# The first late query half moved into the turns, the bias transpose apart from the weights, and the scores ahead of both maxima in even turns with a lump

### What does this kernel compute?

```python
def attention(x):                       # B, N, D = 4, 1024, 128; H, hd = 16, 8
    qkv = layernorm(x) @ qkv_w.T + qkv_b
    q, k, v = split into heads
    q = q * cos + rotate_half(q) * sin  # the same for k
    attn = softmax(q @ k.T * hd ** -0.5)
    return merge(attn @ v) @ proj_w.T + proj_b

def experts(x):                         # E = 8
    z = layernorm(x)
    onehot = one_hot(argmax(z @ gate_w.T))
    return z + sum over e of onehot[e] * (z @ expert_w[e].T)

x = x + attention(x)
x = x + experts(x)
```

### Which lines change?

The weights' transpose no longer waits for the bias DMA: the biases get a turn of their own in the ring of double banks ("biases"), after the transposes of the tokens. The late query projection leaves the prologue; its two parts go to turns 1 and 3, each with one bank and one copy by ScalarE. The stack loads of the late queries are issued from turn 21 on, one a turn, and counted on a semaphore of their own. In every even turn that has a lump, the score matmuls stand ahead of the two maxima instead of behind them, and both maxima wait until both of their banks are free.

```diff
@@ -46,6 +46,7 @@
 T_VALUES0, T_EXPERTS0, T_TAIL0 = (3, 5, 7, 9), (15, 17), 18
 T_LATE_HIGH, T_LATE_MIDDLE = (3, 9), (4, 11)
 T_FIRST_K1, T_FIRST_Q1 = 6, 13
+T_LATE_Q, T_LATE_QK = T_ROWS + 2, (1, 3)
 T_PV = LAG + 4
 T_OUT = LAG + 19
 Q_VALUES = LAG - 6
@@ -99,13 +100,15 @@
         yield "table", n, 0
     yield "xt", 0, 0
     yield "xt", 0, 1
+    yield "biases",
     yield "late qk", 1
     for n in range(2):
         yield "table", n, 1
-    yield "late qk", 0
     for a in range(2):
         yield "first q", 0, a
     for t in range(END):
+        if t in T_LATE_QK:
+            yield "late qk", 0, T_LATE_QK.index(t)
         if t == T_FIRST_Q1:
             for a in range(2):
                 yield "first q", 1, a
...
...
@@ -341,7 +344,11 @@
             if qk:
                 eng.dma_start(k_st[rows, b % 2, :, :], split_sb[heads, 1, K_PARTS[r], :]).then_inc(s_stack[b % 2], 16)
             else:
-                eng.dma_start(q_st[rows, b % 2, half, :, :], split_sb[heads, 0, Q_PARTS[r], half * HALF:(half + 1) * HALF]).then_inc(s_stack[b % 2], 16)
+                eng.dma_start(q_st[rows, b % 2, half, :, :], split_sb[heads, 0, Q_PARTS[r], half * HALF:(half + 1) * HALF]).then_inc(s_stack[b % 2] if b or not half else s_stack0, 16)
+
+        def stacked(b):
+
+            return 16 * (LOADS * (b // 2 + 1) - (EACH if b % 2 == 0 else 0))
 
         def place_ones(eng, par):
             for j in range(PAIR):
@@ -353,8 +360,9 @@
             load_x0(sp, 0)
             sp.dma_start(w_nat[:, :, :], qkv_w.rearrange("(c p) d -> p c d", p=P)).then_inc(s_wqkv, 16)
             load_x0(sp, 1)
-            sp.dma_start(b_cols[:, :], qkv_b[0:2 * D].rearrange("(c p) -> p c", p=P), allow_slow_non_contiguous=True).then_inc(s_wqkv, 16)
-            sp.wait_ge(s_wqkv, 32)
+            sp.dma_start(b_cols[:, :], qkv_b[0:2 * D].rearrange("(c p) -> p c", p=P), allow_slow_non_contiguous=True).then_inc(s_bqk, 16)
+            sp.wait_ge(s_wqkv, 16)
+            sp.wait_ge(s_bqk, 16)
             sp.wait_ge(s_x0[0], 32)
             sp.wait_ge(s_x0[1], 32)
             sp.wait_ge(s_ones, 1)
@@ -443,7 +451,11 @@
                                     sp.dma_start(rc[to:to + ROW_TILE // 2, qk, 1, :], rc[of:of + ROW_TILE // 2, qk, 0, :]).then_inc(s_turned[qk], 16)
 
                 for b in range(B):
-                    for at in [t - turn_of("stack", b)] if b else [2 * t, 2 * t + 1]:
+                    if b == 0:
+                        now = [2 * t, 2 * t + 1] if t < EACH else [2 * EACH + t - T_LATE_Q] if t >= T_LATE_Q else []
+                    else:
+                        now = [t - turn_of("stack", b)]
+                    for at in now:
                         if not 0 <= at < LOADS:
                             continue
                         if b == 0 and at in (EACH, 2 * EACH):
@@ -502,7 +514,7 @@
             pool.wait_ge(s_lo0, 2)
             for n, qk in enumerate((1, 0)):
                 cols = slice(HALF, N)
-                pool.wait_ge(s_sfree, S_AT["late qk", qk] + 1)
+                pool.wait_ge(s_sfree, S_AT[("late qk", 1) if qk else ("late qk", 0, 1)] + 1)
                 for a, table in ((0, cos_t), (1, sin_t)):
                     nc.gpsimd.tensor_tensor(rc1[:, qk, a, :], rc1[:, qk, a, :], table[:, cols], ALU.mult).then_inc(s_prod1, 1)
                 pool.wait_ge(s_prod1, 2 * n + 2)
@@ -538,7 +550,9 @@
                 i, cols = (b - 1) * 4 + n, slice(f * HALF, (f + 1) * HALF)
                 pool.wait_ge(s_rope, i + 1)
                 if n == 0:
-                    pool.wait_ge(s_stack[(b - 1) % 2], 16 * LOADS * ((b - 1) // 2 + 1))
+                    pool.wait_ge(s_stack[(b - 1) % 2], stacked(b - 1))
+                    if b == 1:
+                        pool.wait_ge(s_stack0, 16 * EACH)
                 rope, res = rc[:, qk, 0, :], rc[:, qk, 1, :]
                 high, middle, low = [split_sb[:, qk, part, cols] for part in range(SPLITS)]
                 nc.gpsimd.tensor_copy(high, rope).then_inc(s_hi, 1)
@@ -685,8 +699,7 @@
                 nc.scalar.activation(v_nat[:, b % 2, 2 * n:2 * n + 2, :].rearrange("p t d -> p (t d)"), src[:, 0:2 * P], ACT.Copy).then_inc(s_sfree, 1)
 
             src = filled_with("weights")
-            nc.scalar.activation(w_t[:, :, :].rearrange("p c d -> p (c d)"), src[:, 0:5 * P], ACT.Copy)
-            nc.scalar.activation(b_qk[:, :, :].rearrange("p a b -> p (a b)"), src[:, 5 * P:5 * P + 4], ACT.Copy).then_inc(s_sfree, 1)
+            nc.scalar.activation(w_t[:, :, :].rearrange("p c d -> p (c d)"), src[:, 0:5 * P], ACT.Copy).then_inc(s_sfree, 1)
 
             def table_half(half):
                 for n, table in enumerate((cos_t, sin_t)):
@@ -697,6 +710,9 @@
             table_half(0)
             xt_copy(0, 0, UT)
             xt_copy(0, 1, UT)
+            src = filled_with("biases",)
+            nc.scalar.activation(b_qk[:, :, :].rearrange("p a b -> p (a b)"), src[:, 0:4], ACT.Copy).then_inc(s_sfree, 1)
+
             def high_first(n, qk):
                 act.wait_ge(s_rope0, n + 1)
                 nc.scalar.activation(split_sb[:, qk, 0, 0:HALF], rc[:, qk, 0, :], ACT.Copy).then_inc(s_hi0, 1)
@@ -705,10 +721,11 @@
                 act.wait_ge(s_res0, n + 1)
                 nc.scalar.activation(split_sb[:, qk, 1, 0:HALF], rc[:, qk, 1, :], ACT.Copy).then_inc(s_mid0, 1)
 
-            def late_qk(qk):
-                src = filled_with("late qk", qk)
+            def late_k():
+                src = filled_with("late qk", 1)
+                act.wait_ge(s_sfree, S_AT["biases",] + 1)
                 for a in range(2):
-                    ins = nc.scalar.activation(rc1[:, qk, a, :], src[:, a * HALF:(a + 1) * HALF], ACT.Identity, bias=b_qk[:, a, qk:qk + 1])
+                    ins = nc.scalar.activation(rc1[:, 1, a, :], src[:, a * HALF:(a + 1) * HALF], ACT.Identity, bias=b_qk[:, a, 1:2])
                 ins.then_inc(s_sfree, 1)
 
             def first_q(f):
@@ -717,12 +734,11 @@
                     nc.scalar.activation(q_st[:, 1, f, a, :], src[:, 0:HALF], ACT.Copy).then_inc(s_sfree, 1)
 
             high_first(0, 1)
-            late_qk(1)
+            late_k()
             high_first(1, 0)
             middle_first(0, 1)
             middle_first(1, 0)
             table_half(1)
-            late_qk(0)
             first_q(0)
             for t in range(END):
                 hq = due(t, T_OUT, TURNS, HALVES)
@@ -739,6 +755,10 @@
                             act.dma_start(a_raw[:, g % 2, i * BLOCK:(i + 1) * BLOCK],
                                           o_sb[i * CG:i * CG + HD, g % 2, :, :].rearrange("o h (c r) -> o (h c) r", r=BLOCK)).then_inc(t_araw[g % 2], 16)
 
+                if t in T_LATE_QK:
+                    a = T_LATE_QK.index(t)
+                    src = filled_with("late qk", 0, a)
+                    nc.scalar.activation(rc1[:, 0, a, :], src[:, 0:HALF], ACT.Identity, bias=b_qk[:, a, 0:1]).then_inc(s_sfree, 1)
                 for n, qk in enumerate((1, 0)):
                     if t == T_LATE_HIGH[n]:
                         act.wait_ge(s_rope1, n + 1)
@@ -840,7 +860,7 @@
                     c = f * UT + t
                     ins = nc.vector.tensor_scalar(xn[:, f, t, :], x_sb[:, c, :], mv[:, c, 0:1], rstd[:, c:c + 1], ALU.subtract, ALU.mult)
                 ins.then_inc(s_xn, 1)
-            dve.wait_ge(s_sfree, S_AT["weights",] + 1)
+            dve.wait_ge(s_sfree, S_AT["biases",] + 1)
             for n, qk in enumerate((1, 0)):
                 for a, table in ((0, cos_t), (1, sin_t)):
                     src = filled_with("qk", qk, a)
@@ -978,15 +998,12 @@
                     ins = mm(to[:, t * P:(t + 1) * P], xn_t[:, c * P:(c + 1) * P], w_t[:, 4, :], start=True, stop=True)
                 ins.then_inc(s_sfull, 1)
 
-            pe.wait_ge(s_wqkv, 32)
+            pe.wait_ge(s_wqkv, 16)
             pe.wait_ge(s_idp, 1)
             to = fill_s("weights")
             for qk in range(2):
                 mm(to[:, qk * 2 * P:(qk + 1) * 2 * P], w_nat[:, qk, :], id_perm[:, :, :].rearrange("p a f -> p (a f)"), start=True, stop=True)
-            mm(to[:, 4 * P:5 * P], w_nat[:, 2, :], ident, start=True, stop=True)
-            for a in range(2):
-                ins = mm(to[:, 5 * P + 2 * a:5 * P + 2 * a + 2], id_perm[:, a, :], b_cols[:, :], start=True, stop=True)
-            ins.then_inc(s_sfull, 1)
+            mm(to[:, 4 * P:5 * P], w_nat[:, 2, :], ident, start=True, stop=True).then_inc(s_sfull, 1)
 
             def table_half(half):
                 for n in range(2):
@@ -998,17 +1015,22 @@
             table_half(0)
             tokens_t(0, 0, UT)
             tokens_t(0, 1, UT)
+            to = fill_s("biases",)
+            pe.wait_ge(s_bqk, 16)
+            for a in range(2):
+                ins = mm(to[:, 2 * a:2 * a + 2], id_perm[:, a, :], b_cols[:, :], start=True, stop=True)
+            ins.then_inc(s_sfull, 1)
             pe.wait_ge(s_sfree, S_AT["weights",] + 1)
```

(65 more changed lines are left out.)

### What does the profiler show before the change?

One profiled execution on the slowest core, in us unless ns is written; L12 is line 12 of the kernel. 1 busy time (PEld: TensorE's weight loads), 2 busy tenths in 40 slices (PEclk: granted clock), 3 DMA queues, 4 the chain that ended last, 5 costly groups with the idle time before them and its releaser, 6 DMA issues.

```text
span 837.0 us, 14471 instructions
## 1 busy us (share of the span) xinstructions
PE 775.1 (93%) x4972; PEld 259.4 (31%) x4972; DVE 697.8 (83%) x1322; ACT 604.3 (72%) x797; POOL 388.1 (46%) x531
## 2 busy tenths in 40 slices
PE   6886999999999999989999999999999999999975
PEld 3221222223233333323233333323233323333324
DVE  3686788999988989999988989998999999999303
ACT  2312778777788778878788778787787878787861
POOL 5324554235565547255566557242524242424352
PEclk9755999999999999999999999999999999999997
DMA  4253201453101211463101011453201010100110
GB/s 109 40 65 52 52 15 34 52 96 53 46 22 49 56 30 39 60 97 49 50 17 53 28 36 39 58 95 47 53 3 47 8 40 16 30 26 27 35 39 13
DMA packets 49624, 37.18 MB, mean 44 GB/s; under 512 B 20632, under 2 KB 42912, under 8 KB 49552
## 3 DMA queue, kind: packets, MB, share of 16 engines
q1 hardware_dynamic: 48634, 35.77, 21.7%
q10 hardware_dynamic: 918, 0.49, 0.3%
HBM read 15.16 MB, written 2.40 MB: 21 GB/s over the span
## 4 chain that ended last, share of the span: by engine, by line
PE 76%; DVE 12%; ACT 4%; issue 3%; DMA 2%; POOL 1%; SPq 1%; DVEq 0%; ACTq 0%; POOLq 0%
PE ps_o L1175 26%; PE ps_m L1055 18%; PE ps_s L1140 14%; DVE mx L940 9%; PE ps_s L1123 8%; ACT prob L811 3%; PE ps_s L1098 2%; DMA q_st<-ms_t 2%; PE ps_s L978 1%; PE ps_s L1106 1%; PE ps_m L1183 1%; ACT rc L779 1%; PE ps_s L970 1%; PE ps_s L1005 1%; PE ps_s L1113 1%
## 5 line engine op out<-in xcount | busy, mean ns | idle before, releaser
L940 DVE TENSOR_REDUCE mx<-ps_m 128x1 f32<-128x512 f32 x1024 | 638.6, 682 | 67.6 <-PE ps_m L1055 67.1
L811 ACT ACTIVATE prob<-ps_s 128x1024 f32<-128x1024 f32 x512 | 504.1, 1022 | 51.0 <-PE ps_s L1140 36.4
L1055 PE MATMUL ps_m<-k_st,q_st 48*128 48x512 bf16 x1024 | 255.2, 393 | 26.9 <-DVE mx L940 25.9
L1175 PE MATMUL ps_o<-prob,v_ring 128*32 128x512 f32 x2048 | 273.0, 605 | 0.1
L1140 PE MATMUL ps_s<-q_st,k_st 51*128 51x512 bf16 x1024 | 222.3, 385 | 13.7 <-DMA q_st<-ms_t 7.6
L1055 PEld LDWEIGHTS ps_m<-k_st,q_st 48*128 48x128 bf16 x1024 | 73.2, 94 | 317.9 <-DVE mx L940 280.3
L650 POOL TENSOR_TENSOR zm<-z_t,oh_bc 128x1024 f32<-128x1024 f32 x30 | 86.3, 2899 | 19.4 <-DMA oh_bc<-max_rows 19.4
L1123 PE MATMUL ps_s<-ew_t,zm 128*128 128x128 f32 x480 | 86.4, 306 | 4.0 <-POOL zm L650 4.0
L658 POOL TENSOR_TENSOR x<-x,e_sb 128x256 f32<-128x256 f32 x45 | 32.7, 727 | 113.9 <-ACT e_sb L797 111.6
L797 ACT ACTIVATE e_sb<-ps_s 128x128 f32<-128x128 f32 x120 | 33.2, 277 | 71.5 <-PE ps_s L1123 70.0
L1123 PEld LDWEIGHTS ps_s<-ew_t,zm 128*128 128x128 f32 x480 | 65.0, 197 | 34.1 <-issue 20.5
(11 more groups left out here) (130 smaller groups left out, 470.8 us busy)
## 6 DMA issues: line engine op xcount, KB each, us to landing
oh_bc<-max_rows SPq DMA_DIRECT2D x15, 512.0 KB, 3.8
q_st<-split_sb SPq DMA_DIRECT2D x96, 64.0 KB
k_st<-split_sb SPq DMA_DIRECT2D x48, 128.0 KB
rc<-rc SPq DMA_DIRECT2D x48, 64.0 KB, 2.0
xres<-in_L_attn_x SPq DMA_DIRECT2D x32, 64.0 KB, 2.3
out<-x SPq DMA_DIRECT2D x31, 64.0 KB, 2.1
a_raw<-o_sb SPq DMA_DIRECT2D x60, 32.0 KB
a_rden<-rden_t SPq DMA_DIRECT2D x15, 128.0 KB
```

The lines of the kernel that those rows point to most:

```text
L811: nc.scalar.activation(prob[:, s % SLOTS, :, :].rearrange("p a q -> p (a q)"), src[:, :], ACT.Exp, scale=SCALE).then_inc(s_sfree, 1)
L940: nc.vector.tensor_reduce(mx[:, hq % 2, j, a, tile, half_k:half_k + 1], src[:, :], AX.X, ALU.max).then_inc(s_mfree, 1)
L1055: mm(to[:, :], q_st[rows, par, half, 2 * hg + a, tile * P:(tile + 1) * P], k_st[rows, par, 2 * hg + a, half_k * HALF:(half_k + 1) * HALF], ...
L1175: ins = mm(ps_o[i * CG:(i + 1) * CG, :], v_ring[:, g % 2, tile, i, :], prob[:, (v + i // 2) % SLOTS, i % 2, :], start=tile == 0, stop=tile ...
```

### How fast was the old version?

| what | us |
|---|---|
| median of 3 runs (835.37 to 839.44) | 837.54 |
| profiled execution, its own time | 838.88 |
| its span in the trace | 837.0 |
| TensorE busy (matmuls) | 775.1 (93%) |
| VectorE busy | 697.8 (83%) |
| ScalarE busy | 604.3 (72%) |
| 1024 reduces of VectorE | 638.6 (0.62 each) |
| 512 exponentials of ScalarE | 504.1 (1.02 mean of one) |
| a pair of turns without other work, 408.11 to 410.81 | 2.70 |
| copy of an expert result by ScalarE | 0.28 |
| weights' load, issue to landing | 4.2 |
| first matmul, released by the bias DMA | at 7.15 |
| first maxima of turn 0 | at 33.36 |

### Faster or slower?

The kernel now needs 0.79% more time.

The kernel after takes 843.94 us (median of 5 runs, 843.52 to 848.38), the kernel before 837.54: ratio 1.0079, 95% interval 1.0057 to 1.0101. It is slower by 0.8%, where 820 us were forecast.

A forecast was written before the change was run, and what follows sets the result against it. From the first lump on, one TensorE stream sets the starts of maxima, scores and lumps, and VectorE can only reduce what stands in three banks. 837.5 - 14 (pairs without work) - 3.5 (start) = 820 us, range 808 to 834.

The forecast's parts named there:

- The step that failed: Pairs of turns with experts (0.64 us): TensorE itself is the limit, the same matmuls only change places; no change forecast.
- The strongest way to the other side: Pairs with experts: TensorE stands 0.3 us for ScalarE's copy in 120 pairs, 36 us more, 856 us; slower had chance 0.07.
- The gain in pairs without work: Pairs of turns without other work: even scores leave the chain, 2.70 to 2.5 us, some 70 pairs, 14 us less.
- The start: Ahead of the loop: earlier weights and the moved late query projection save 3.5 us together, part paid back in turns 1 and 3.
- the 0.7 us set down for the weights: Ahead of the loop: the weights no longer wait for the bias DMA, estimated to save 0.7 us.

The follow-up runs named there:

- the first batch's changes alone: The kernel after with the scores behind both maxima again in all turns, keeping the earlier weights' transpose and the moved late queries: 830.97 us, ratio to before 0.9928.

### Why was the prediction wrong?

**The main cause.** The kernel took 843.94 us instead of the forecast 820 because in every even turn with a lump the scores were moved ahead of two maxima that had covered a wait. The double banks are two, so the even scores use the bank that the odd turn's extra work has just filled, and ScalarE must have read it. Before, odd scores and both even maxima ran meanwhile (by their starts each pair of matmuls takes 0.22 us), and ScalarE's copy of 0.28 us ended 0.06 us before the even scores came. After, only the odd scores run meanwhile. The even scores still start 0.44 us behind them, 0.05 us after the copy's end, and the two maxima, which could have filled that time, come another 0.23 us later. Pairs of turns with experts went from 2.68 to 2.87 us, and the 165 pairs with work of that kind lost 31.6 us; that is more than the 18.6 us of the pairs without work and the 7.9 us of the start together (in the traces 837.0 + 31.6 - 18.6 - 7.9 = 842.1).

Two runs show it. With the scores ahead only where the odd turn had no such work, the kernel took 820.91 us instead of 843.94, and most of those pairs were back at 2.68. With the copy cut from 278 to 171 ns (one of its 128 columns, the others left out) and all of TensorE's work left as it was, the even scores started 0.32 us behind the odd ones, again 0.05 us after the copy's end; the pairs fell to between 2.76 and 2.81 and the kernel to 836.11.

TensorE takes its matmuls in the order of the program. The Trainium skill says so in "TensorE: Matmul & The Clock Gate", section "The mechanism": "strict FIFO, no reordering". The trace agrees: in a pair with experts the two maxima start at 717.78 us, behind scores that start at 717.55, and without their common wait for both banks they came no earlier (pairs with experts took 2.87 us either way). The wait itself can't simply be dropped: the Trainium skill, in "PSUM — Partial Sum Buffer", section "PSUM bank collisions raise a hardware error", says that the chip doesn't arbitrate when TensorE writes a bank while another engine reads it. No run here shows that.

**The step that failed.** The prediction said of the pairs with experts that TensorE itself is the limit and that the same matmuls only change places there. It summed the matmuls and left the wait that their order covered at zero. The order was the slack: the copy lets the even scores start 0.44 us after the odd scores, two groups of matmuls of 0.22 us stood there, and moving the maxima away leaves one. The 0.22 us that are then uncovered cost 0.19 us a pair in the mean, where nothing was forecast.

**The rival that held.** The strongest way to the other side was just this, scores standing for ScalarE's copy in pairs with experts, priced at 0.3 us in 120 pairs, 36 us. The place was right; measured were 0.19 us in most of the experts' pairs, 23.7 us in 112 such pairs, and other pieces (output projection, transposes, projections of the next batch, values) paid another 7.9 us in 53 pairs. A slower kernel got a chance of 0.07, though the trace before showed how tight it was: the copy ended at 713.09 us and the even scores started at 713.15, with the two maxima in between the odd scores and them.

**The gain in pairs without work.** Forecast were 0.2 us in some 70 pairs, 14 us. Measured were 2.70 to 2.49 us where the odd turn is empty, and 18.6 us over the 89 pairs with nothing or only rows and gates, against the kernel with the first batch's changes alone. The mechanism and the size of one pair were right; more pairs gained than were counted. That the kernel with the scores ahead only there took 820.91 us, close to the 820 forecast for the whole change, is chance: the start and the light pairs gained more than forecast, and pairs with work lost 5.4 us, nearly all of it right behind light pairs, where a maximum waits for VectorE.

**The start.** Forecast were 3.5 us. The first batch's two changes alone took the kernel from 838.06 us, measured beside it, to 830.97, 7.1 us. The first maxima came 3.9 us earlier in the kernel after (29.47 instead of 33.36 us), which is the forecast's part. Nearly all of it is the late query projection, 3.78 us in the chain before: ahead of it, where only the weights' change can count, the late key projection started at 20.43 instead of 20.61 us in the chain (19.54 to 21.10 in the experiments), so the 0.7 us set down for the weights don't show there. The forecast missed that the late queries' stack loads also left the DMA queue ahead of the rows of the maxima, whose landing fell from 11.01 to 8.06 us, and the first scores wait for it.

**That VectorE was not it.** The change also made both maxima wait until both their banks are free. Without that wait the kernel took 843.15 us in a single run, and pairs with experts stayed at 2.87 us.

**What stays open.** With the short copy the pairs with experts still take some 0.1 us more than before (2.76 to 2.81 against 2.68). The starts put that down to the same wait, but no run took the copy away altogether. How the start's 7.1 us split between the two changes of the first batch was not tried alone, nor whether the late queries' loads are what made the rows of the maxima land sooner.

### What carries over to other kernels?

In a stream that runs in order, a piece of work that looks movable may be what covers another piece's wait: before moving it, write down for each buffer how long its reader takes and what the producer does meanwhile. A move that gains where a turn is light may lose where it is heavy; work it out for both, and make it only where the buffer that it needs next is free anyway (here 820.91 us, against 843.94 with the move everywhere and 830.97 without it). An engine with idle time of 29% can still set the pace through the two buffers it empties.

### What did the hardware show?

A copy of 128 x 1 on ScalarE took 171 ns and one of 128 x 128 took 278 ns, so only 107 ns go with the 127 more columns. The scores that reuse the copy's bank started 0.05 to 0.06 us after its end with either length (0.14 in the pairs of turns 7 and 23 of 32), and the matmuls behind them 0.22 to 0.23 us later, as when TensorE had not stopped (0.22): the stop cost no more than its own length. The chain shows 0.39 us instead of 0.22 for a pair of matmuls after a stop only because it then counts them from their start to their modelled end.
